# Finding where each node's edges begin: a two-level search of the sorted edge list in place of one-hot matmuls

### Which function is being tuned?

```python
h = relu(layernorm(x))
x = x + segment_sum(relu([h[dst], h[src], edge32] @ W1 + b1) @ W2 + b2, dst)          # layer 0
x = x + elu(segment_sum(h[src] * softmax_over_segment(edge_weight), dst))             # layer 1
x = x + segment_max((h[dst] - h[src]) @ theta.T + theta_b + (h @ phi.T + phi_b)[src], dst)  # layer 2
msum = segment_sum(mlp3([h[src], h[dst], edge16]), dst); cnt = segment_sum(1, dst)    # layer 3
x = x + (h + msum / max(cnt, 1))
```

### What was edited?

The host hands over one more small array, `bound`: the last `dst` of each block of 256 edges (784 values). Per node (99 columns c of 128 nodes; column 0 is the node before each partition's first), the end of its run is found in two steps:

1. ScalarE applies Sign to (node + 0.5 - bound) over the 784 bounds, summing into `sign_sum`: 99 ACTIVATEs of 784 columns. VectorE makes the block number from each sum, nine columns at a time (`find_blocks`, 11 groups).
2. POOL gathers for each of 128 nodes its block of 256 `dst` values (1 KB a partition) with one indirect DMA for each column, 99 in all, into a ring of 8 buffers. VectorE counts the values that are at most the node's number (`count_in_blocks`), writing the 0/1 row to PSUM and the sum to `below`.

The end is 256 x block + below, the start is the end of the node before. The one-hots, their 1568 matmuls, the row sums and the trip through DRAM are gone. The layernorms are spread over the groups of the search. The 14 writes of zeros now begin at once, two in flight, one behind each group of signs. The loads of the edge weights and the layer weights move behind them on ScalarE's queue.

```diff
@@ -37,7 +37,9 @@
 GROUP = CH * CHUNK
 RING = 2 * CH
 NODE_BLOCKS = 7
-COUNT_COLS = 32
+SEARCH_BLOCK = 256
+SEARCH_STEP = 9
+SEARCH_RING = 8
 BIG = 3.0e38
@@ -90,8 +92,9 @@
     B = N // P
     E = dst_in.shape[0]
     EC = E // P
-    LO = P
-    HI = N // LO
+    BOUNDS = E // SEARCH_BLOCK
+    STEPS = (B + 1) // SEARCH_STEP
+    ZEROS = EC // 16
+        bound_i = sb("bound_i", [P, BOUNDS], i32)
+        bound = sb("bound", [P, BOUNDS])
+        sign = sb("sign", [P, 2, BOUNDS], bf16)
+        node_id_i = sb("node_id_i", [P, B + 1], i32)
+        node_id = sb("node_id", [P, B + 1])
+        node_half = sb("node_half", [P, B + 1])
+        sign_sum = sb("sign_sum", [P, B + 1])
+        block_id = sb("block_id", [P, B + 1])
+        block_idx = sb("block_idx", [P, B + 1], i32)
+        block_dst = sb("block_dst", [P, SEARCH_RING, SEARCH_BLOCK], i32)
+        below = sb("below", [P, B + 1])
 
 
         idx = sb("idx", [P, NCH, TJ], i32)
@@ -303,6 +307,8 @@
 
         @block.sync
         def _(sp):
+            sp.dma_start(bound_i[:, :], bound_in.rearrange("(o n) -> o n", o=1).to_broadcast([P, BOUNDS]))\
+              .then_inc(bounds_in, 16)
             x_view = x_in.rearrange("(p b) d -> p b d", p=P)
@@ -393,17 +399,11 @@
 
         @block.gpsimd
         def _(pool):
+            pool.iota(node_id_i[:, :], pattern=[[1, B + 1]], base=-1, channel_multiplier=B).then_inc(node_id_set, 1)
             pool.memset(ident[:, :], 0.0).then_inc(ident_set, 1)
             pool.wait_ge(ident_set, 1)
             pool.affine_select(out=ident[:, :], in_=ident[:, :], compare_op=ALU.not_equal, fill=1.0,
                                base=0, pattern=[[-1, P]], channel_multiplier=1).then_inc(ident_done, 1)
-            pool.iota(low_ids_i[:, :], pattern=[[1, LO]], base=0, channel_multiplier=0).then_inc(node_id_set, 1)
-            pool.iota(node_id_i[:, :], pattern=[[1, B]], base=0, channel_multiplier=B).then_inc(node_id_set, 1)
-
-            pool.memset(above[:, :], 1.0).then_inc(ident_set, 1)
-            pool.wait_ge(ident_set, 2)
-            pool.affine_select(out=above[:, :], in_=above[:, :], compare_op=ALU.is_gt, fill=0.0,
-                               base=0, pattern=[[1, P]], channel_multiplier=-1).then_inc(ident_done, 1)
             pool.memset(G[:, :, :, :].rearrange("p a b c -> p (a b c)"), 0.0).then_inc(G_zeroed, 1)
 
             def scatter(v, q):
@@ -413,6 +413,16 @@
                     pool.indirect_dma_start(first_rows, bass.IndirectOffsetOnAxis(ap=first_edge[:, b:b + 1], axis=0),
                                             h[:, b, 0:D], None).then_inc(h_scattered[v], 16)
 
...
+            dst_blocks = dst_in.rearrange("(n e) -> n e", e=SEARCH_BLOCK)
+            for c in range(B + 1):
+                if c % SEARCH_STEP == 0:
+                    pool.wait_ge(blocks_found, c // SEARCH_STEP + 1)
+                if c >= SEARCH_RING:
+                    pool.wait_ge(block_counted, c - SEARCH_RING + 1)
+                pool.indirect_dma_start(block_dst[:, c % SEARCH_RING, :], None, dst_blocks,
+                                        bass.IndirectOffsetOnAxis(ap=block_idx[:, c:c + 1], axis=0))\
+                    .then_inc(block_in[c % SEARCH_RING], 16)
+
             pool.wait_ge(G_zeroed, 1)
             pool.wait_ge(idx_in, 16)
             for l in range(4):
@@ -423,7 +433,8 @@
                     if l == 0 and n == RING:
 
                         pool.wait_ge(places_made, 1)
-                        pool.wait_ge(rows_zeroed, 16 * (EC // 16 // ZERO_STEP))
+                        for i in range(2):
+                            pool.wait_ge(rows_zeroed[i], 16 * ((ZEROS // ZERO_STEP + 1 - i) // 2))
                         for q in range(NQ):
                             scatter(0, q)
                     if n >= RING:
                 for pair in range(PAIRS):
                     pool.wait_ge(rows_stored[pair], 16 * TURNS * (l + 1))
                 v = l + 1
...
 
+            zero_view = first_rows[0:E, :].rearrange("(p r q) d -> p r (q d)", p=P, q=16)
+
+            def zero(n):
+                if n >= ZEROS // ZERO_STEP:
+                    return
+                if n >= 2:
+                    act.wait_ge(rows_zeroed[n % 2], 16 * (n // 2))
+                act.dma_start(zero_view[:, n * ZERO_STEP:(n + 1) * ZERO_STEP, :],
+                              zeros[:, :].rearrange("p (o q) -> p o q", o=1).to_broadcast([P, ZERO_STEP, 16 * D]))\
+                   .then_inc(rows_zeroed[n % 2], 16)
+
+            act.wait_ge(zeros_set, 1)
+            zero(0)
+            act.wait_ge(search_set, 1)
+            for g in range(STEPS):
+                for c in range(g * SEARCH_STEP, (g + 1) * SEARCH_STEP):
+                    if c >= 2:
+                        act.wait_ge(signs_summed, c - 1)
+                    act.activation(sign[:, c % 2, :], bound[:, :], ACT.Sign, bias=node_half[:, c:c + 1], scale=-1.0,
+                                   accum_out=sign_sum[:, c:c + 1]).then_inc(signs_summed, 1)
+                zero(g + 1)
+                for q in range(2 * g - 2, min(2 * g, NQ)):
+                    if q >= 0:
+                        sqrt_var(0, q)
+            for n in range(STEPS + 1, ZEROS // ZERO_STEP):
+                zero(n)
+
+            act.wait_ge(same_made, 2)
+            act.dma_start(same_row.rearrange("(p c) -> p c", p=P), e_half[:, :]).then_inc(same_stored, 16)
+            act.dma_start(restart_row.rearrange("(p c) -> p c", p=P), e_half2[:, :]).then_inc(same_stored, 16)
             act.dma_start(e_w[:, :], w_in.rearrange("(p c) -> p c", p=P)).then_inc(w_edge_in, 16)
             for part, data in weight_loads:
...
-                sqrt_var(0, q)
-
-            act.wait_ge(same_made, 2)
...
@@ -562,33 +584,7 @@
 
         @block.tensor
         def _(pe):
-
-            def count_edges(k, start, stop):
-                last = pe.matmul(pO[0][0:HI, 0:LO], high_hot[:, k, :], low_hot[:, k, :], start=start, stop=stop)
...
-
-            pe.wait_ge(ident_done, 2)
-            pe.wait_ge(totals_made, 1)
-            pe.matmul(pO[1][0:HI, 0:1], above[0:HI, 0:HI], row_total[:, :], start=True, stop=True)\
-              .then_inc(totals_summed, 1)
+            pe.wait_ge(ident_done, 1)
             pe.wait_ge(G_zeroed, 1)
@@ -694,6 +690,11 @@
                 dve.wait_ge(vector_done, own[0])
 
             dve.memset(zeros[:, :], 0.0).then_inc(zeros_set, 1)
+            dve.wait_ge(node_id_set, 1)
+            link(dve.tensor_copy(node_id[:, :], node_id_i[:, :]))
+            link(dve.tensor_scalar(node_half[:, :], node_id[:, :], 0.5, None, ALU.add))
+            dve.wait_ge(bounds_in, 16)
+            dve.tensor_copy(bound[:, :], bound_i[:, :]).then_inc(search_set, 1)
             link(dve.memset(eps[:, :], 1e-5))
             link(dve.memset(h[:, :, D:D + 1], 1.0))
             link(dve.memset(K[:, RING - 1, CHUNK - 1:CHUNK], 0.0))
@@ -719,72 +720,57 @@
...
-            for q in range(NQ):
-                if q < 2:
-                    dve.wait_ge(x_loaded[q], 16)
-                layernorm(0, q)
-                if q:
-                    finish_norm(0, q - 1)
-            finish_norm(0, NQ - 1)
...
-            def one_hots(i, fixed):
-                for half in range(2):
...
-                    for hot, ids, width in ((high_hot, e_max, HI), (low_hot, e_tmp, LO)):
-                        last = dve.tensor_tensor(
-                            hot[:, ks, :],
-                            low_ids[:, 0:width].rearrange("p (o w) -> p o w", o=1).to_broadcast([P, HALF, width]),
-                            ids[:, cols].rearrange("p (k o) -> p k o", o=1).to_broadcast([P, HALF, width]),
-                            ALU.is_equal)
-                    last.then_inc(hot_made, 1)
...
+            def find_blocks(g):
+
+                cs = slice(g * SEARCH_STEP, (g + 1) * SEARCH_STEP)
+                dve.wait_ge(signs_summed, (g + 1) * SEARCH_STEP)
+                link(dve.tensor_scalar(block_id[:, cs], sign_sum[:, cs], 0.5, BOUNDS / 2, ALU.mult, ALU.add))
+                link(dve.tensor_scalar(block_id[:, cs], block_id[:, cs], BOUNDS - 1.0, None, ALU.min))
+                dve.tensor_copy(block_idx[:, cs], block_id[:, cs]).then_inc(blocks_found, 1)
+
+            def count_in_blocks(g):
+
+                for c in range(g * SEARCH_STEP, (g + 1) * SEARCH_STEP):
+                    dve.wait_ge(block_in[c % SEARCH_RING], 16 * (c // SEARCH_RING + 1))
+                    if c >= 2:
+                        dve.wait_ge(block_counted, c - 1)
+                    dve.tensor_scalar(pH1[c % 2][:, 0:SEARCH_BLOCK], block_dst[:, c % SEARCH_RING, :],
+                                      node_id[:, c:c + 1], 0.0, ALU.is_le, ALU.add, accum_out=below[:, c:c + 1])\
+                       .then_inc(block_counted, 1)
+
+            for g in range(STEPS):
+                find_blocks(g)
+                for q in range(2 * g - 2, min(2 * g, NQ)):
+                    if q >= 0:
```

(48 more changed lines are left out.)

81 lines of the change are left out of this document (4 added, 77 removed).

### What did one profiled run look like?

How to read it: one execution, slowest core, us unless ns; L and a number is a source line. 1 busy time by engine, 2 the same in 40 slices (tenths; PEclk the granted TensorE clock), 3 DMA queues, 4 the chain that set the end, 5 groups by cost and what they waited for, 6 DMA issues and landing times.

```text
span 9107.3 us, 89783 instructions
## 1 busy us (share of the span) xinstructions
PE 5595.3 (61%) x20680; PEld 3611.8 (40%) x20680; DVE 3713.7 (41%) x3278; ACT 2471.7 (27%) x5619; POOL 6532.1 (72%) x6871
## 2 busy tenths in 40 slices
PE   3438878878813333333316777777753888888883
PEld 3426666666612222222202222222222666656662
DVE  9935555555542222222242222222223555555553
ACT  0013333333312222222231111111111444444441
POOL 2077777777767777777767777777777777777776
PEclk9996676676655555555555555555555899998996
DMA  5024444444443222222222222222222444444442
GB/s 213 1 73 99 98 100 98 99 99 98 95 46 61 61 60 60 61 61 60 60 43 47 50 50 48 50 50 50 50 39 48 92 93 92 92 92 92 93 92 49
DMA packets 1055157, 662.73 MB, mean 73 GB/s; under 512 B 648044, under 2 KB 962786, under 8 KB 1054950
## 3 DMA queue, kind: packets, MB, share of 16 engines
q1 hardware_dynamic: 819232, 449.81, 18.3%
q0 software_dynamic: 219520, 169.88, 13.5%
q10 hardware_dynamic: 16326, 42.31, 1.2%
HBM read 448.48 MB, written 212.90 MB: 73 GB/s over the span
## 4 chain that ended last, share of the span: by engine, by line
POOL 70%; issue 24%; DVE 3%; PE 1%; DMA 1%; DVEq 0%; ACTq 0%; ACT 0%; POOLq 0%; SPq 0%
POOL G L432 64%; POOL R L443 4%; POOL first_rows L413 2%; DVE high_hot L755 2%; DVE low_hot L755 0%; DMA ex<-ex_row 0%; PE pO L652 0%; DMA G<-table,idx 0%; PE pT L613 0%; PE pH L627 0%; PE pH L638 0%; ACTq L460 0%; DVEq L755 0%; DVE h L719 0%; DMA prefix<-O 0%
## 5 line engine op out<-in xcount | busy, mean ns | idle before, releaser
L432 POOL DMA_INDIRECT G<-table,idx x6272 | 5939.8, 947 | 1987.7 <-issue 1908.0
L613 PE MATMUL pT<-ident,G 128*112 128x128 f32 (+2 forms) x6272 | 1444.0, 376 | 2951.7 <-ACT G L534 1431.7
L613 PEld LDWEIGHTS pT<-ident,G 128*112 128x112 f32 (+2 forms) x6272 | 867.4, 165 | 3446.7 <-issue 3398.2
L846 DVE TENSOR_TENSOR_SCAN S<-mask_f,S,pH 128x512 f32<-128x512 bf16 (+1 forms) x1176 | 1501.5, 1277 | 1502.0 <-PE pH L631 1471.6
L830 DVE TENSOR_TENSOR_SCAN K<-mask_f,K,pT 48x512 f32<-48x512 bf16 x784 | 1007.7, 1285 | 1972.7 <-PE pT L613 1835.3
L652 PEld LDWEIGHTS pO<-w,S 128*128 128x128 f32 x6272 | 1600.4, 328 | 519.0 <-issue 468.6
L652 PE MATMUL pO<-w,S 128*128 128x48 f32 x6272 | 1457.5, 387 | 0.5 <-ACT O L542 0.5
L509 ACT ACTIVATE K<-pT 48x512 f32<-48x512 f32 x1176 | 693.1, 589 | 1850.8 <-PE pT L613 1837.7
L542 ACT ACTIVATE O<-pO 128x192 f32<-128x192 f32 (+1 forms) x1568 | 518.8, 331 | 2283.7 <-PE pO L654 1489.0
L627 PE MATMUL pH<-K,w 128*128 128x512 f32 (+1 forms) x1568 | 1121.5, 807 | 2.3 <-ACT K L509 2.3
L846 DVE TENSOR_TENSOR_SCAN S<-mask_f,S,pT 49x512 f32<-49x512 f32 x392 | 498.5, 1272 | 1467.9 <-PE pT L613 1467.6
(11 more groups left out here) (103 smaller groups left out, 1596.6 us busy)
## 6 DMA issues: line engine op xcount, KB each, us to landing
prefix<-O SPq DMA_DIRECT2D x588, 192.0 KB
G<-table,idx POOLq DMA_INDIRECT x6272
mask_f<-same_row SPq DMA_DIRECT2D x392, 256.0 KB
G<-first_rows SPq DMA_DIRECT2D x784, 96.0 KB
mask_f<-decay_row SPq DMA_DIRECT2D x196, 196.0 KB
prefix<-O SPq DMA_DIRECT2D x196, 196.0 KB
first_rows<-zeros ACTq DMA_DIRECT2D x14, 2688.0 KB, 8.4
K<-in_ea_dram SPq DMA_DIRECT2D x588, 64.0 KB, 2.3
```

The lines of the kernel that those rows point to most:

```text
L432: pool.indirect_dma_start(G[:, slot, j, 0:widths[l]], None, table[l], bass.IndirectOffsetOnAxis(ap=idx[:, n, j:j + 1], axis=0))\
L613: last = pe.transpose(o[0:rows_T, :, j], G[:, c.slot, j, 0:rows_T], ident[:, :])
L846: dve.tensor_tensor_scan(S[r, c.slot % 4, :], mask_of(c, r), data, S[r, (c.slot - 1) % 4, CHUNK - 1:CHUNK], op0, op1)\
```

### What were the times without the change?

| What | Value |
|---|---|
| median of 3 runs | 9113.13 us |
| the profiled execution, its own time | 9109.0 us |
| its span in the trace | 9107.3 us |
| busy: POOL, PE, DVE, ACT | 6532.1, 5595.3, 3713.7, 2471.7 us |
| POOL's indirect DMAs | 6272 of L432, 392 of L443, 196 of L413 |
| shares of the chain that ended last | POOL 70%, issue 24%, DVE 3% |

### Faster or slower?

New time over old: 0.9726, so faster.

Eight executions of the changed kernel gave a median of 8863.9 us (8862.3 to 8865.8), eight of the kernel before on the same chip 9113.4. The ratio is 0.9726, with a 95% interval from 0.9716 to 0.9737: 249.5 us less. 8859 had been forecast. The profiled execution has a span of 8858.7 us, against 9107.3.

A forecast was written before the change was run, and what follows sets the result against it. POOL was taken as the bound, with a 337.1 us hole for `first_edge`. Scatter moving from 454.2 to about 200 saves 254.2 us: 9109.0 becomes 8854.8, plus 4.1 to the median, 8859 us; 8-in-10 range 8838 to 8907.

The follow-up runs named there:

- zeros_late: The changed kernel with all 14 writes of zeros issued behind the last group of signs, two in flight, instead of one behind each group; 8884.0 us.
- ring15: The changed kernel with a ring of 15 buffers for gathered blocks in place of 8, nothing else changed; 8857.2 us.
- ring15_one: The changed kernel with a ring of 15 buffers in place of 8 and the writes of zeros one in flight instead of two; 8851.2 us.
- double: The changed kernel with each block gathered a second time into an idle buffer that is waited for but not counted; 8965.3 us.
- best_b: The changed kernel with ring 15, zeros one in flight from the second sign group, groups of 3 columns, layernorms spread singly, counts three groups behind; 8840.7 us.

### What carries over to other kernels?

Where GpSimd issues indirect DMAs all the time, count its DMAs, not their bytes: a search that fetches a whole block of 1 KB costs a DMA as much as one row of 192 bytes. Price a landing by the traffic that will be in flight beside it after the change, not by rows from a quieter stage; the DMA share alone doesn't give it. Lengthen a ring only together with thinning that traffic. A wait for a bulk transfer doesn't belong ahead of the small operations of an engine on which others depend.

### What did the runs show of the hardware that was not expected?

- The same transfer lands two to eleven times later beside bulk writes: a gather of 128 KB after 3.0 us at 0.52 to 0.54 of the engines (zeros_late up to 100 us) and 7.1 at 0.99; a store of 168 KB after 3.1 us (zeros_late), 10.9 (the change) and 34.4 (ring15). The engines' share doesn't order these: ring15_one, at 1.04 and 1.00 too, has 10.7.
- VectorE's first conversion, 128x99 elements, took 3155 ns while GpSimd cleared `G` for 3084 ns; an operation of the same size on VectorE, `node_half`, took 210:

```profile
L694 DVE CAST node_id<-node_id_i 128x99 f32<-128x99 int32 x1 | 3.2, 3155 | 0.0
L407 POOL MEMSET G<- 128x3584 f32 x1 | 3.1, 3084 | 0.0
...
L695 DVE TENSOR_SCALAR node_half<-node_id 128x99 f32<-128x99 f32 x1 | 0.2, 210 | 0.0
```

  The two run side by side, from 1.60 to 4.75 and from 1.61 to 4.69 us, and the same stands in ring15, zeros_late, double and best_b. That looks like the same hold in the other direction, but no run varies it. It cost nothing here, as the bounds land later.
- A count with a sum is two records, 486 and 141 ns, and they overlap: counts start 0.40 us apart. Where the 0/1 row goes to SBUF the second takes 82 ns.
